# In every group TensorE makes ScalarE's chunk first and VectorE's second

### Which function is being tuned?

```python
prev = x
for k in range(len(ws)):
    h = prev.shape[1]
    z = jnp.einsum('bmd,bhd->bdmh', x, prev).reshape(b, D, m * h)
    t = jnp.einsum('bdc,co->bdo', z, ws[k]) + bs[k]
    t = jnp.transpose(t, (0, 2, 1))
    norm = jnp.sqrt(jnp.sum(t * t, axis=(-2, -1), keepdims=True))
    t = t / norm
    logit.append(t)
    prev = t
return jnp.sum(jnp.concatenate(logit, axis=1), axis=-1)
```

### What does the change do?

The loop over the two chunks of a group runs in the other order: ScalarE's chunk, then VectorE's. Banks, waits, groups, and all that stands between the groups stay as they are.

```diff
                 high = wh[:, k, a:a + w, :].rearrange("p m o -> p (m o)")
                 low = wl[:, k, a:a + w, :].rearrange("p m o -> p (m o)")
-                for e in (DVE, POOL):
+                for e in (POOL, DVE):
                     rows = slice((2 * h + e) * 128, (2 * h + e + 1) * 128)
                     bank_free(e, num)
                     to = inner[e][num % (DVE_SLOTS, ACT_SLOTS)[e]][:, 0:w * UNITS]
```

### Where does the old version spend its time?

The page is one execution under the profiler, slowest core; times in us unless marked ns, Lnnn a source line. Parts: engine busy times, 40 slices in busy tenths (PEclk is TensorE's granted clock), DMA queues, the critical chain, the costliest instruction groups (busy, mean ns, idle before and its releaser), DMA issues. The chain is left out here.

```text
span 2013.7 us, 34490 instructions
## 1 busy us (share of the span) xinstructions
PE 1963.1 (97%) x8452; PEld 1543.7 (77%) x8452; DVE 1708.1 (85%) x5753; ACT 1554.4 (77%) x5326; POOL 1719.8 (85%) x1410
## 2 busy tenths in 40 slices
PE   4999999999999999999999999999999999999997
PEld 2777777777777777777777777777777777777786
DVE  5888888888888888888888888888888888888887
ACT  3777778777777778787778777787877777877887
POOL 1989888889888888888898888898888988888986
PEclk9999999999999999999999999999999999999999
DMA  7110111101111101111101111011111011110100
GB/s 195 38 37 7 40 40 39 38 20 24 40 40 38 38 5 41 40 40 37 22 22 40 40 38 38 6 40 40 40 38 26 18 40 40 38 39 6 39 2 2
DMA packets 52284, 71.09 MB, mean 35 GB/s; under 512 B 16353, under 2 KB 22098, under 8 KB 52082
## 3 DMA queue, kind: packets, MB, share of 16 engines
q1 hardware_dynamic: 52082, 68.89, 14.5%
HBM read 67.30 MB, written 1.57 MB: 34 GB/s over the span
## 5 line engine op out<-in xcount | busy, mean ns | idle before, releaser
L349 ACT ACTIVATE products<-inner,xrow 128x128 f32<-128x128 f32 x4992 | 1419.6, 377 | 406.1 <-PE inner L630 365.6
L501 DVE SCALAR_TENSOR_TENSOR part<-inner,xrow,part 128x128 f32<-128x128 f32 x4608 | 1284.7, 341 | 197.8 <-PE inner L630 193.9
L628 PE MATMUL inner<-wh,ph 128*128 128x512 f32 (+1 forms) x2560 | 1089.2, 425 | 13.7 <-DVE part L501 9.8
L253 POOL TENSOR_TENSOR wide<-wide,products 128x512 f32<-128x512 f32 (+1 forms) x768 | 944.2, 1248 | 61.2 <-ACT products L349 54.8
L630 PE MATMUL inner<-wh,pl 128*128 128x512 f32 (+1 forms) x2560 | 987.7, 386 | 0.0
L629 PE MATMUL inner<-wl,ph 128*128 128x512 f32 (+1 forms) x2560 | 987.5, 386 | 0.0
L628 PEld LDWEIGHTS inner<-wh,ph 128*128 128x128 f32 x2560 | 481.0, 188 | 173.0 <-DVE part L501 42.6
L629 PEld LDWEIGHTS inner<-wl,ph 128*128 128x128 f32 x2560 | 482.1, 188 | 132.4 <-issue 52.2
L630 PEld LDWEIGHTS inner<-wh,pl 128*128 128x128 f32 x2560 | 480.9, 188 | 93.3
L253 POOL TENSOR_TENSOR wide<-products 128x512 f32<-128x512 f32 x256 | 331.1, 1298 | 173.0 <-ACT products L349 170.6
L240 POOL TENSOR_TENSOR x<-x,xa 117x512 f32<-117x512 f32 (+1 forms) x220 | 282.6, 1303 | 41.0 <-DMA x<-x 41.0
(11 more groups left out here) (33 smaller groups left out, 449.8 us busy)
## 6 DMA issues: line engine op xcount, KB each, us to landing
x<-x SPq DMA_DIRECT2D x64, 546.0 KB
x<-x SPq DMA_DIRECT2D x32, 468.0 KB
xa<-x SPq DMA_DIRECT2D x32, 234.0 KB
ws<-w SPq DMA_DIRECT2D x8, 512.0 KB, 14.6
xrow<-xr SPq DMA_DIRECT2D x32, 78.0 KB, 1.9
out<-outb SPq DMA_DIRECT2D x96, 16.0 KB, 1.4
ws<-w SPq DMA_DIRECT2D x2, 448.0 KB, 14.1
w0s<-w0a SPq DMA_DIRECT2D x1, 351.0 KB
```

What stands on the lines that cost most here:

```text
L253: nc.gpsimd.tensor_tensor(sum_, before, products[:, (pair * GROUPS + g) % PRODUCT_SLOTS, cols], ALU.add).then_inc(adds, 1)
L349: ins = nc.scalar.activation(products[:, num % PRODUCT_SLOTS, cols], inner[POOL][num % ACT_SLOTS][:, cols], ACT.Copy, scale=xrow[i % 2][:, ...
L501: ins = nc.vector.scalar_tensor_tensor(to, source, scalar, sum_, ALU.mult, ALU.add)
L628: nc.tensor.matmul(to, ph[k][:, rows], high, start=True, stop=False)
```

### How fast was the old version?

| | before |
|---|---|
| median of 3 runs | 2014.74 us |
| profiled execution | 2015.47 us, span 2013.7 us |
| TensorE matmuls busy | 1963.1 us (97%) |
| VectorE busy | 1708.1 us (85%) |
| ScalarE busy | 1554.4 us (77%) |
| GpSimd busy | 1719.8 us (85%) |
| granted TensorE clock, mean | 0.996 |

### Did it help?

The kernel needs nearly the same time, 0.19% more.

The changed kernel takes 2019.28 us (median of 17 runs, 2017.93 to 2020.58), the kernel before 2015.44 us (17 runs, 2013.81 to 2016.59). The ratio is 1.0019, with a 95% interval of 1.0012 to 1.0026: slower by 0.19%, 3.8 us. The forecast was 2016.5 us (2009 to 2025), with 0.5 on "within 0.2%".

The account below looks back on a forecast made before the run. TensorE was taken to bound the kernel, busy for 97% of the span. The sum 2014.74 + 21.8 - 18.6 - 0.5 = 2017.4 us, less smaller VectorE waits, gave 2016.5 us, 8 times in 10 between 2009 and 2025.

Parts of the forecast that it names:

- within 0.2%: Whole kernel: time changes by no more than 0.2% either way, chance 0.5.
- second term: Start of a tile: TensorE's wait for VectorE's bank goes, 31 x 0.6 = 18.6 us gained.
- TensorE bounds the kernel and the swap is neutral in a stream of groups: Full groups: TensorE is busy 97% of the span; each chunk and its bank's deadline move together by about 0.68 us.
- The loss, 32 x 0.68 = 21.8 us at group 17: First chunk of group 17: TensorE waits about 0.68 us more for group 15's bank, held by ScalarE's L311, in every tile.
- The gain at the tile's start, 31 x 0.6 = 18.6 us: Tile's start: the 0.49 us wait for VectorE's bank and about 0.1 us of slower matmuls come back, 31 times.
- the late need: Tile's start: with ScalarE's chunk first, TensorE needs VectorE's bank 0.68 us later and doesn't wait.
- smaller waits of VectorE: Places not named: smaller VectorE waits go too, bringing the likeliest case from 2017.4 to 2016.5 us.
- The end: End of the kernel: GpSimd gets its last products earlier, perhaps another half microsecond gained.
- The strongest way to slower, 2036 us: Tile's start: VectorE, fed 0.68 us later, slips by as much; the wait stays and only the loss remains, about 2036 us.
- The chances: Whole kernel: faster by over 0.2%: 0.15, within 0.2%: 0.5, slower by over 0.2%: 0.35.

### Why was the prediction right, and by what its second term came about?

**The main cause.** The change moves a cost from VectorE's bank to ScalarE's. It adds one wait of TensorE in each tile, before the first chunk of group 17, which costs 0.69 us, and takes one away at the start of the tile, which gives back 0.55 us, of the 61.5 us of a tile. The two nearly cancel, and 3.8 us more are left. The loss is shown by both directions. With group 17 alone put back into the old order the kernel took 1997.7 us, 21.6 us less than the changed one, and with group 17 alone swapped in the kernel before it took 2037.5 us, 22.1 us more than that (2015.4 us). The mechanism is shown by a third run: with ScalarE's read of the first transposes put after its products of group 15 the changed kernel took 1992.3 us, while TensorE's order stayed as it was.

**TensorE bounds the kernel and the swap is neutral in a stream of groups: right.** All places but groups 0, 16, 17, 37 and 39 of a tile changed by less than 0.03 us. Where a reader gets its chunk one place earlier, it also frees the bank one place earlier, and the bank is wanted one place earlier too; for the other reader all three are one place later.

**The loss, 32 x 0.68 = 21.8 us at group 17: right in place, cause and size.** The forecast was that ScalarE's first read of the transposes (L311) waits for TensorE's transposes behind group 15, which the change doesn't move, so that ScalarE frees the bank of group 15 as late as before while TensorE wants it a chunk sooner. ScalarE's idle time before L311 grew from 0.43 to 1.12 us, so that it gave up its head start there. The two groups 16 and 17 together take 0.69 us more.

On the queue behind this, the Trainium skill (TensorE: Matmul & The Clock Gate, Architectural detail: the array is 16× 32×32, not 1× 128×128) says that ScalarE takes its instructions strictly in order, while TensorE may pull a weight load ahead of matmuls that are still running. By that rule, ScalarE can't do the products of group 15 while its read in front waits. The trace agrees: ScalarE was idle from 989.77 to 990.89, although the last matmul of that chunk had started at 989.56 and ScalarE starts on a chunk 0.43 us behind that elsewhere; and moving the read one place later in the program took the wait away.

**The gain at the tile's start, 31 x 0.6 = 18.6 us: near in size, wrong in its step.** The forecast said that VectorE frees its bank as late as before and that TensorE merely wants it 0.68 us later. But VectorE is earlier too. VectorE's reciprocal of the root (L411) waits for ScalarE's square root (L330), which stands behind ScalarE's products of group 31, and these come a chunk sooner. In the timeline of the kernel before, VectorE stood idle for it:

```profile
1013.17 0.47 PE L628 MATMUL inner<-wh,ph 128*128 128x512 f32 x1
...
1014.55 0.76 DVE L411 RECIPROCAL rroot<-acc 128x96 f32<-128x96 f32 x1 [0.89 <-ACT acc L330]
```

and in that of the changed kernel it doesn't:

```profile
1015.85 0.47 PE L628 MATMUL inner<-wh,ph 128*128 128x512 f32 x1
...
1016.57 0.75 DVE L411 RECIPROCAL rroot<-acc 128x96 f32<-128x96 f32 x1
```

L411 starts 0.72 us behind TensorE's first chunk of group 32 (the L628 shown), before 1.38 us, and VectorE keeps this lead of 0.66 us up to the next tile: its last run of fields before the tile's start begins at 1025.91 instead of 1023.91, each set against that first chunk 10.06 instead of 10.74 us. VectorE's idle time before L411 fell from 29.0 us in 33 waits to 1.3 us in 2. That this alone suffices to remove the wait was shown with group 0 put back into the old order, where TensorE wants VectorE's bank as early as before: the step into the tile stayed at 0.54 us (before the change 1.01), though that kernel took 2025.9 us by a new wait for ScalarE's bank two groups on. So the late need wasn't required. By the rows of the kernel before it would have been enough too (the bank came free near 1024.36 and would be wanted near 1024.59), but no run shows it alone. That the forecast has nearly the right size on a step that wasn't needed is in part luck. The wait was indeed a backlog of VectorE, as forecast: with only its column sum of 0.68 us moved from group 36 to group 38, the kernel before took 1999.4 us, 16.0 us less, in the old order.

**The sum.** By the traces the loss is 32 x 0.69 = 22.1 us, where the forecast had 21.8. The gain at the tile's start is 31 x 0.55 = 17.1 us, where it had 18.6; this is the larger miss. For smaller waits of VectorE the forecast took off 0.9 us: one was found, in group 37 (32 x 0.06 = 1.9 us), and other groups gave back 32 x 0.03 = 1.0 us. The end is 0.7 us shorter, where the forecast had 0.5. The forecast also started from the median of three runs, 2014.74, where 17 runs give 2015.44. The beginning of the changed kernel's trace, up to the third group of the first tile, is 0.3 us longer; whether the change has a part in that wasn't settled.

**The strongest way to slower, 2036 us: its premise fell, its price was right.** It asked that VectorE slip by as much as it is fed later, so that the wait at the tile's start stays beside the new one. VectorE came earlier instead. The kernel before with group 17 alone swapped has both waits, and took 2037.5 us.

**The chances.** The sum of two terms of about 20 us with opposite signs left 2.7 us. The measured 0.19% stands just inside of the 0.2%, and its interval (0.12% to 0.26%) reaches beyond, so that it is luck on which side of that line it fell.

### What carries over to other kernels?

When the order of two producers in a ring of banks is turned, look for the places where a reader is held by something that doesn't turn with it: there the reader has a whole chunk's time less, and one such place in forty cost 22 us of 2015 here. A profile names them in advance, by an idle time of the reader with another releaser than its chunk (0.43 us behind the transposes) and a bank that comes free with next to no slack. And a change that seems neutral by its time can be two large effects: with ScalarE's read of the transposes one place later, the same swap makes the kernel 18.6 us faster (2010.87 to 1992.27).

### What did the runs show that was not expected?

An engine that got its chunks later worked sooner: VectorE's chunks come second in the group, yet VectorE ran 0.66 us earlier through the last eight groups, since it was held there by ScalarE and not by its own chunks.

A wait of TensorE costs more than it lasts. At group 17 of the changed kernel, where the first matmul of a chunk was held for a bank, its weight load started with it (both at 992.81) instead of while the matmul ahead was under way, and the next chunk followed after 0.80 us instead of 0.68. The same showed at the wait in the kernel before, where load and matmul started at 990.85 and the matmul behind the chunk at 991.65, though TensorE had lost only 0.06 us by standing; at the start of a tile it was 0.77 us (1024.39 to 1025.16). Taking the almost invisible wait at group 17 away by the later read of ScalarE gave 0.16 us a tile, 4.5 us in all. The granted clock was 1.00 from 988 to 996 us in both traces, so that the 0.12 us are not the clock's. That the late weight load is their cause is read from the rows: a chunk behind the transposes, whose load is late without any wait for a bank (988.62 for a matmul at 988.64), takes 0.78 us too. No run separates it.

That TensorE loads weights ahead of running matmuls is stated by the Trainium skill (TensorE: Matmul & The Clock Gate, Architectural detail: the array is 16× 32×32, not 1× 128×128). The trace agrees: in an undisturbed stream each load starts while the matmul before it is under way, and at the wait it doesn't.
